# Filter rows repeated in memory and skewed by their load; the next batch normalised by ScalarE within the query stages

**Trace summary.** The page is one execution under the profiler, slowest core; times in us unless marked ns, Lnnn a source line. Parts: engine busy times, 40 slices in busy tenths (PEclk is TensorE's granted clock), DMA queues, the critical chain, the costliest instruction groups (busy, mean ns, idle before and its releaser), DMA issues. The chain is left out here.

```text
span 6608.7 us, 98868 instructions
## 1 busy us (share of the span) xinstructions
PE 6349.4 (96%) x33540; PEld 2802.4 (42%) x33540; DVE 5241.7 (79%) x6957; ACT 2926.2 (44%) x3826; POOL 3704.6 (56%) x2011
## 2 busy tenths in 40 slices
PE   6999999999999999998799999999999999999899
PEld 3433344433334443333244444444444444444344
DVE  6666776666777666675599999999999999998787
ACT  3444544444444444443454444444444444444111
POOL 2565555555555556553466766766666666666000
PEclk9999999999999999999899999999999999999999
DMA  4222222322222232222222222222222222222677
GB/s 128 71 66 61 51 68 69 73 68 63 57 62 67 70 73 65 61 42 53 71 73 87 80 71 86 81 72 85 81 74 83 81 76 81 82 79 70 159 183 174
DMA packets 698905, 528.38 MB, mean 80 GB/s; under 512 B 497456, under 2 KB 598320, under 8 KB 698480
## 3 DMA queue, kind: packets, MB, share of 16 engines
q1 hardware_dynamic: 698480, 522.47, 29.7%
HBM read 306.35 MB, written 148.34 MB: 69 GB/s over the span
## 5 line engine op out<-in xcount | busy, mean ns | idle before, releaser
L1114 POOL TENSOR_TENSOR c_z<-c_z 128x1024 f32<-128x1024 f32 (+1 forms) x512 | 1096.5, 2142 | 845.5 <-DVE c_z L1389 825.1
L440 POOL TENSOR_TENSOR a_base<-a_base,a_probs 128x1024 f32<-128x1024 f32 x512 | 1209.9, 2397 | 631.6 <-PE a_ps L568 556.7
L775 DVE TENSOR_REDUCE a_max<-a_ps 128x1 f32<-128x512 f32 x2048 | 1320.0, 684 | 190.8 <-PE a_ps L480 187.7
L1177 PE MATMUL c_y<-c_u_hi,c_toe 128*128 128x512 f16 x3584 | 1359.7, 379 | 7.0 <-DVE c_z L1389 4.7
L1178 PE MATMUL c_y<-c_u_lo,c_toe 128*128 128x512 f16 x3584 | 1359.6, 379 | 0.0
L1179 PE MATMUL c_y<-c_u_hi,c_toe 128*128 128x512 f16 x3584 | 1359.4, 379 | 0.0
L697 ACT ACTIVATE a_probs<-a_score 128x1024 f32<-128x1024 f32 x768 | 771.3, 1023 | 533.3 <-PE a_score L556 470.4
L1389 DVE TENSOR_TENSOR c_z<-c_y,c_cT 128x512 f32<-128x512 f32 x1024 | 679.6, 682 | 178.1 <-PE c_y L1179 173.3
L1268 ACT ACTIVATE c_u_hi<-c_u 128x1024 f16<-128x1024 f32 x512 | 539.9, 1054 | 600.8 <-DVE c_u L1363 591.4
L1381 DVE TENSOR_TENSOR c_u_lo<-c_u,c_u_hi 128x1024 f16<-128x1024 f32 x512 | 761.0, 1496 | 3.0 <-ACT c_u_hi L1268 3.0
L480 PE MATMUL a_ps<-a_ks,a_qs 96*128 96x512 f16 x2048 | 748.6, 383 | 3.3 <-DVE a_max L775 1.1
(11 more groups left out here) (158 smaller groups left out, 9491.2 us busy)
## 6 DMA issues: line engine op xcount, KB each, us to landing
c_toe<-toeplitz_halves SPq DMA_DIRECT2D x64, 704.0 KB, 5.6
a_xin<-in_x SPq DMA_DIRECT2D x64, 512.0 KB, 4.7
a_xres<-in_x SPq DMA_DIRECT2D x32, 1024.0 KB, 5.9
a_qs<-a_qk_hi SPq DMA_DIRECT2D x512, 64.0 KB, 2.0
x_rows<-a_xres SPq DMA_DIRECT2D x32, 1024.0 KB, 4.4
c_xr<-x_rows SPq DMA_DIRECT2D x64, 512.0 KB, 7.0
c_cT<-in_ctx_T SPq DMA_DIRECT2D x64, 512.0 KB, 3.7
c_cr<-in_ctx SPq DMA_DIRECT2D x64, 512.0 KB, 5.1
```

The lines of the kernel that those rows point to most:

```text
L440: nc.gpsimd.tensor_tensor(base[:, g % 2, heads, :], base[:, g % 2, heads, :], block_of(g, t)[:, heads, :], ALU.add).then_inc(added, 1)
L775: nc.vector.reduce_max(maxima[:, g % 2, chunk, c:c + 1], bank[:, :], AX_X).then_inc(freed, 1)
L1114: nc.gpsimd.tensor_tensor(zz[:, :, 0:width], zz[:, :, 0:width], zz[:, :, width:2 * width], ALU.add).then_inc(tree_step, 1)
L1177: nc.tensor.matmul(out[:, :], w_hi, hi[:, cols], start=first, stop=False, skip_group_check=True)
```

**Starting point.**

| what | value |
|---|---|
| time, median of 3 runs | 6607.71 us |
| the profiled execution | 6610.6 us, its span 6608.7 us |
| TensorE busy | 6349.4 us (96%) |
| VectorE, ScalarE, GpSimd busy | 5241.7, 2926.2, 3704.6 us |
| TensorE busy, 300 to 3300 us / 3600 to 6100 us | 2836.59 of 3000 / 2499.09 of 2500 us |
| TensorE busy, 3000 to 3050 us / 3050 to 3100 / 3100 to 3150 / 3150 to 3200 | 49.33 / 38.62 / 31.60 / 42.79 of 50 us |
| granted clock in the same four stretches | 1.00 / 0.93 / 0.84 / 0.92 |
| normalise on VectorE, 128x1024 (line 744) | median 1.28 us; ScalarE's high half of the same size (line 628) 1.04 us |
| load of the Toeplitz blocks, 704 KB | 5.6 us from issue to landing |

**Task.**

```python
def reference(x, skip, ctx, Wq, Wk, Wv, memory, memory_norm, memory_weight, k, weight, weight_scale, bias):
    # x, ctx: (16, 512, 1024) f32; Wq (1024, 1024); Wk, Wv (256, 1024); k: (64, 1024)
    def attn(x):                       # 4 x 8 heads of 32, keys and values shared by 4
        q, kk, v = x @ Wq.T, x @ Wk.T, x @ Wv.T
        a_dot = softmax(q_heads @ k_heads.T / sqrt(32)) @ v_heads
        sigma = elu(q.reshape(b, s, 4, 256))
        a_mem = sigma @ memory / (sigma @ memory_norm)
        w = sigmoid(memory_weight)
        return a_dot * (1 - w) + a_mem * w
    def xattn(v):                      # 64 channels x 8 heads, along the 1024 columns
        kv = v[:, :, :, None, :] * ctx[:, :, None, :, :]
        y = causal_convolution(kv, k) + kv * skip      # by FFT in the reference
        return einsum('bhijl,bhil->bhjl', y, ctx)
    def ffn(x):
        scale = max(max(abs(x)) / 448, 1e-7)
        return einsum('bsi,oi->bso', float8_e4m3(x / scale), weight * weight_scale) + bias
    x = x + attn(layernorm(x))
    x = x + xattn(layernorm(x))
    return x + ffn(layernorm(x))
```

**Patch.** The filter is written to memory as 128 equal, unshifted rows, high and low halves beside each other (960 KB for a channel, where 704 KB of shifted blocks stood). The load takes each row one element further left, in two transfers instead of one. In attention the four normalisations of the next batch leave VectorE for ScalarE, one in each of q0 to q3 (q3 and q4 for the first batch), between relu and the high half of the sum; two of the high halves (xn_hi) move to that same place. GpSimd makes -mean * rstd with one more small operation. VectorE's low halves (xn_lo) in q2 and q3 now wait for GpSimd's sum of that stage. Semaphores and names follow.

```diff
 BN_AT = {"k0": (0, 1), "k1": (2, 3)}
-NORM_AT = {"q0": (0, 1), "q1": (2, 3)}
-HI_FIRST = {"q4": 0, "q5": 1, "v0": 2, "v1": 3}
+NORM_AT = {"q0": (0,), "q1": (1,), "q2": (2,), "q3": (3,)}
+HI_FIRST = {"q4": (0,), "q5": (1,), "v0": (2,), "v1": (3,)}
 LO_FIRST = {"q5": 0, "q6": 1}
-HI_AT = {"q1": 0, "q2": 1, "v0": 2, "v1": 3}
+HI_AT = {"q1": (0,), "q2": (1,), "v0": (2,), "v1": (3,)}
...
+        nmean = stats[:, 0, 0, 0:NS]
...
                     if not has_next and 2 <= g < 2 + TOE_AHEAD:
-                        copy_toeplitz(sp, k_pad, toeplitz, toe_done, g - 2)
+                        copy_filter(sp, k_pad, k_rows, rows_done, g - 2)
...
             def norm_scale(n):
 
-                pool.wait_ge(stats_done, n + 1)
+                pool.wait_ge(stats_done, 2 * n + 2)
                 nc.gpsimd.tensor_tensor(rstd[:, :], veps[:, :], mhalf[:, :], ALU.pow).then_inc(rstd_done, 1)
+                pool.wait_ge(rstd_done, 2 * n + 1)
+                nc.gpsimd.tensor_tensor(veps[:, :], nmean, rstd[:, :], ALU.mult).then_inc(rstd_done, 1)
...
+            def normalised(n, st):
+
+                act.wait_ge(rstd_done, 2 * n + 2)
+                nc.scalar.activation(xin[:, st, :], xin[:, st, :], ACT.Identity, bias=veps[:, st:st + 1], scale=rstd[:, st:st + 1]).then_inc(norm_done, 1)
...
+                def prepare(stage):
+                    for st in (NORM_AT if has_prev else NORM_FIRST).get(stage, ()):
+                        normalised(b + 1, st)
+                    for st in (HI_AT if has_prev else HI_FIRST).get(stage, ()):
+                        xn_hi(b + 1, hi_of[st], st)
...
                             nc.scalar.activation(rq[:, t % 2, :], bank, ACT.Relu, scale=1.0 / (XN_S * W_S)).then_inc(eq_done, 1)
+                            if has_next:
+                                prepare(stage)
                             sigma_hi(t)
-                    if has_next and stage in (HI_AT if has_prev else HI_FIRST):
-                        st = (HI_AT if has_prev else HI_FIRST)[stage]
-                        if st == 2:
-                            act.wait_ge(sum_done, 8 * (b + 1))
-                        xn_hi(b + 1, hi_of[st], st)
+                    elif has_next:
+                        act.wait_ge(sum_done, 8 * (b + 1))
+                        prepare(stage)
...
                     nc.vector.tensor_scalar(veps[:, :], mv[:, :, 1], LN_EPS, None, ALU.add).then_inc(stats_done, 1)
+                    nc.vector.tensor_scalar(nmean, mv[:, :, 0], -1.0, None, ALU.mult).then_inc(stats_done, 1)
...
                         for st in (BN_AT if has_prev else BN_FIRST).get(stage, ()):
                             bn(b + 1, st)
-                        for st in (NORM_AT if has_prev else NORM_FIRST).get(stage, ()):
-                            normalise(b + 1, st)
                         if stage in (LO_AT if has_prev else LO_FIRST):
                             st = (LO_AT if has_prev else LO_FIRST)[stage]
+                            dve.wait_ge(sum_done, b * 8 + i + 1)
                             xn_lo(b + 1, lo_of[st], hi_of[st], st)
...
-def copy_toeplitz(sp, k_pad, toeplitz, toe_done, h):
-
-    for at, width, dst in ((P, K_T * P, 0), (P + D + P, K_S * P, K_T * P)):
-        row = k_pad[h, 0, at:]
-        shifted = bass.AP(row.tensor, row.offset, [[K_W, 2], [-1, P], [1, width]])
-        sp.dma_start(toeplitz[h, :, :, dst:dst + width].rearrange("p n e -> n p e"), shifted).then_inc(toe_done[h % 4], 16)
+def copy_filter(sp, k_pad, k_rows, rows_done, h):
+
+    row = k_pad[h, 0, :]
+    repeated = bass.AP(row.tensor, row.offset, [[0, P], [1, 2 * K_W]])
+    sp.dma_start(k_rows[h], repeated).then_inc(rows_done[h % 4], 16)
+
+
+def skewed(k_rows, h, at, width):
+
+    row = k_rows[h, 0, at:]
+    return bass.AP(row.tensor, row.offset, [[2 * K_W - 1, P], [K_W, 2], [1, width]])
...
             def load_filter(h, q):
-                sp.wait_ge(toe_done[h % 4], 32 * (h // 4 + 1))
-                sp.dma_start(toe[:, q, :, :], toeplitz[h]).then_inc(t_in[q], 16)
+                sp.wait_ge(rows_done[h % 4], 16 * (h // 4 + 1))
+                for at, width, dst in ((P, K_T * P, 0), (P + D + P, K_S * P, K_T * P)):
+                    sp.dma_start(toe[:, q, :, dst:dst + width], skewed(k_rows, h, at, width)).then_inc(t_in[q], 16)
...
-                pe.wait_ge(t_in[q], pair_count(h, q))
+                pe.wait_ge(t_in[q], 2 * pair_count(h, q))
...
-    toeplitz = nc.dram_tensor("toeplitz_halves", [NHC, P, 2, (K_T + K_S) * P], F16).ap()
+    k_rows = nc.dram_tensor("filter_rows", [NHC, P, 2 * K_W], F16).ap()
```

More of the change, by code:

```diff
@@ L130, with attention_phase @@
 CHUNKS = [4, 0, 1, 2, 3, 5]
-def attention_phase(nc, x, W_T, memory, memory_norm, memory_weight, k, ident, ident_in, k_pad, toeplitz, toe_done, head_sums, x1, nb):
+def attention_phase(nc, x, W_T, memory, memory_norm, memory_weight, k, ident, ident_in, k_pad, k_rows, rows_done, head_sums, x1, nb):
     with ExitStack() as ctx:
@@ L740, in bn @@
                     nc.vector.tensor_scalar(veps[:, :], mv[:, :, 1], LN_EPS, None, ALU.add).then_inc(stats_done, 1)
+                    nc.vector.tensor_scalar(nmean, mv[:, :, 0], -1.0, None, ALU.mult).then_inc(stats_done, 1)
             def normalise(n, st):
-                dve.wait_ge(rstd_done, n + 1)
+                dve.wait_ge(rstd_done, 2 * n + 2)
                 nc.vector.tensor_scalar(xin[:, st, :], xin[:, st, :], mv[:, st, 0:1], rstd[:, st:st + 1], ALU.subtract, ALU.mult).then_inc(norm_done, 1)
@@ L908, with conv_phase @@
 W_ORDER = [4, 5, 6, 7, 0, 1, 2, 3]
-def conv_phase(nc, x1, ctx_in, ctx_T, k_pad, toeplitz, toe_done, skip, ident, group_in, x2, absmax, moments, weight_T, weight_scale, w_hi, w_lo, nh):
+def conv_phase(nc, x1, ctx_in, ctx_T, k_pad, k_rows, rows_done, skip, ident, group_in, x2, absmax, moments, weight_T, weight_scale, w_hi, w_lo, nh):
     NL = D // P
@@ L1068, in channel @@
                 if h + TOE_AHEAD < nh:
-                    copy_toeplitz(sp, k_pad, toeplitz, toe_done, h + TOE_AHEAD)
+                    copy_filter(sp, k_pad, k_rows, rows_done, h + TOE_AHEAD)
                 if not has_next:
@@ L1723, in decoder_layer @@
     k_pad = nc.dram_tensor("filter_halves", [NHC, 2, K_W], F16).ap()
-    toeplitz = nc.dram_tensor("toeplitz_halves", [NHC, P, 2, (K_T + K_S) * P], F16).ap()
+    k_rows = nc.dram_tensor("filter_rows", [NHC, P, 2 * K_W], F16).ap()
     with (
[L1726 to L1729, removed]
+        nc.semaphore("rows_done0") as rows_done0,
+        nc.semaphore("rows_done1") as rows_done1,
+        nc.semaphore("rows_done2") as rows_done2,
+        nc.semaphore("rows_done3") as rows_done3,
         nc.sbuf_tensor("ident", [P, P], F32) as ident,
     ):
-        toe_done = [toe_done0, toe_done1, toe_done2, toe_done3]
-        attention_phase(nc, x, W_T, memory, memory_norm, memory_weight, k, ident, ident_in, k_pad, toeplitz, toe_done, head_sums, x1, B)
+        rows_done = [rows_done0, rows_done1, rows_done2, rows_done3]
+        attention_phase(nc, x, W_T, memory, memory_norm, memory_weight, k, ident, ident_in, k_pad, k_rows, rows_done, head_sums, x1, B)
         with (
@@ L1739, in decoder_layer @@
         ):
-            conv_phase(nc, x1, context, context_T, k_pad, toeplitz, toe_done, skip, ident, group, x2, absmax, moments, weight, weight_scale,
+            conv_phase(nc, x1, context, context_T, k_pad, k_rows, rows_done, skip, ident, group, x2, absmax, moments, weight, weight_scale,
                        w_hi, w_lo, NHC)
```

**Forecast.** TensorE was taken to bound the kernel, with only its idle time in attention able to move. The terms -29 - 4 - 6 - 2 + 1 = -40 us gave 6568 us, range 6555 to 6590 us.

**Effect.** Change in run time: -0.73%.

The changed kernel takes 6562.01 us (median of 4 runs, 6558.54 to 6562.57), the kernel before 6609.95 us beside it (6604.26 to 6614.39). The ratio is 0.9927, 95% interval 0.991 to 0.9944: 48 us less.

A forecast was written before the change was run, and what follows sets the result against it.

The forecast's parts named there:

- The main mechanism: Last attention batch: 128 rows outermost let the filter copy use all engines, mrow lands near when needed; 29 us less.
- its three larger terms: Attention: filter copies 29 us with 4 us of clock, 14 batches 6 us, first batch 2 us, all gains.
- the theory: Few engines slow the filter copy: rows outermost give about 6571 us, repeated rows with halves outermost about 6618 us.
- that term: Last attention batch: 960 KB copied in about 8 us, taking back 10 of each 11.3 us wait for mrow, 29 us.
- The clock term: Last attention batch: the clock that falls to 0.84 around the waits for mrow recovers, about 4 us less.
- The convolution: Convolution: TensorE is full, 2499.09 us of 2500, so shorter or longer transfers buy nothing.
- Attention, the later batches: q4 of 14 batches: qk_lo about 2 us sooner, xn_lo waits some 1.5 us; net 0.45 us each, 6 us.
- Attention, the first batch: First attention batch: VectorE sheds four normalisations, 2 us less.
- The start: Start of the kernel: GpSimd's extra small operation costs 1 us.

The follow-up runs named there:

- the attention part alone: Kernel before, with only the next batch's normalisations and some high halves moved to ScalarE and VectorE's low halves behind GpSimd's sum, Toeplitz copies as before: 6602.72 us.

**Why the prediction was right.**

**What was forecast and what came.** The forecast was 6568 us (6555 to 6590), faster, as 29 us from the filter copies, 4 us from the clock, 6 us from the later batches, 2 us from the first, less 1 us at the start. Measured were 6562.01 us against 6609.95, 47.9 us less. The main mechanism was right; that the sum of 40 us came so near is in part luck, as its three larger terms were off by 5 to 6 us each, not all in the same direction.

**The main cause.** It is the outermost dimension of the filter's copy in the last batch of attention, and with it how much of the sixteen DMA engines the copy uses. The copy of before had an outermost dimension of 2, ran at a share of 0.13 of the engines and some 45 GB/s for about 16 us, and held up a 4 KB transfer of maxima (mrow) behind it; TensorE stood still three times for 11.3 us, 34.0 us in all. With that copy's dimensions turned, so that 128 rows are outermost (in mirrored order, which makes the output wrong but moves the same bytes), the kernel took 6571.62 us instead of 6611.42, and the waits were gone. With the changed kernel's repeated rows written with the two halves outermost it took 6616.61 us, and the waits came back as 46.8 us. Both gave what the theory had said to within 2 us. That two engines carry the slow copy is inferred: the share of 0.13 is what two of sixteen would give (0.125), but the trace does not name the engines. The Trainium skill has the rule, in "DMA: Bandwidth & Descriptors", under "Why a DMA increments its semaphore by 16 and not by 1": the number of engines is the largest up to 16 that divides the slowest dimension of both sides. The traces of these four kernels agree, with 2 outermost at about 50 GB/s, and 128 at up to 256 GB/s (704 KB) and 424 GB/s (960 KB).

**The size of that term.** The forecast took back 10 of each 11.3 us (which is 30 us, not the 29 of the sum), because at the rate of the load of the Toeplitz blocks (704 KB in 5.6 us) the new copy was to take 8 us and leave mrow slightly late. It landed after 4.8 us, and the whole 34.0 us went. The clock term was 4 us; 39.1 us gained inside the last batch's head groups, less 34.0, leave 5.1 us, which are put down to the clock by subtraction. The granted clock of the stretches 3050 to 3100 and 3100 to 3150 us rose from 0.93 and 0.84 to 1.00. Together this term was 33 us and came out at 39.

**The convolution.** It was to gain nothing, since TensorE was busy 2499.09 of 2500 us there. From the first transpose of the convolution to the first matmul of the last phase 2920.9 us became 2919.8, although the copies carried 960 KB instead of 704 and the loads came in two pieces.

**Attention, the later batches.** The chain was forecast step by step: ScalarE's new work fits into its wait for GpSimd; VectorE's low half of the queries and keys in stage q3 (qk_lo) comes sooner; its low half of the next batch (xn_lo) then waits about 1.5 us for GpSimd's sum; and the first maximum, for which TensorE waits, gains 0.45 us a batch. ScalarE's waits for the sum fell from 360.7 to 222.7 us, qk_lo came 2.07 us sooner, VectorE waited 1.46 us, and TensorE's wait fell from 2.17 to 1.66 us, by 0.51. From the first batch's product of values to the last one's the trace is 10.6 us shorter (2909.8 instead of 2920.4); the waits of 14 batches explain 7.3 (30.5 us before, 23.2 after), the other 3.3 us are spread too thinly to be assigned, and stay open. The term was 6 us and came out at 10.6. With the attention part alone the kernel took 6602.72 us, 8.7 us less than before. Which of its moves brings that, the normalisations or the high halves on ScalarE, was not tested apart. That VectorE's wait for the sum takes back most of the gain was shown by leaving it out of the changed kernel: 6542.73 us, with 7.4 us of these waits left of 23.2.

**Attention, the first batch: wrong.** The forecast had it 2 us shorter, since VectorE sheds four normalisations. Its first product of values was read out at 131.3 us instead of 128.0, so it became 3.3 us longer; with the attention part alone it was 132.3. The relief itself came: TensorE's wait of 1.44 us for a maximum in q4 is gone. The step that failed is that the forecast charged the new wait for the sum to the later batches and at nothing to the first, where it falls into q5 and q6 and maxima queue up behind xn_lo. There VectorE waited 1.37 us for the sum, one wait of TensorE grew from 1.07 to 2.53 us and another from 0.2 to 1.6. TensorE's waits for maxima up to 150 us, 9.8 us before, are 11.3 after. Without the wait for the sum they were 8.4, and the first product of values was read out at 126.8 us, 1.2 us sooner than before. Most of the other 1.8 us is the clock. In two of the three profiles with this attention part TensorE ran at half speed after a wait of 2.53 us in q6; in the third it did not, and that batch was read out at 128.7 us. TensorE in q6 of the first batch of the changed kernel (start us, us, operation):

```profile
107.56 0.61 PE L483 MATMUL a_ps<-a_ks,a_qs 96*128 96x512 f16 x1 [2.53 <-DVE a_max L790]
107.97 0.63 PE L465 MATMUL a_score<-a_xT_hi,a_w_hi 128*128 128x512 f16 x1
108.39 0.64 PE L466 MATMUL a_score<-a_xT_lo,a_w_hi 128*128 128x512 f16 x1
...
110.84 0.38 PE L483 MATMUL a_ps<-a_ks,a_qs 96*128 96x512 f16 x1
111.06 0.38 PE L465 MATMUL a_score<-a_xT_hi,a_w_hi 128*128 128x512 f16 x1
```

Matmuls of 512 columns start every 0.42 us for some 3 us, then every 0.22 again: 1.2 and 2.4 GHz. These eight matmuls took some 1.5 us more than they would have at the later pace. The granted clock is 0.73 from 105 to 110 us. With the wait for the sum left out it was 1.00 there, after a wait of 1.07 us.

**The start.** The 1 us for GpSimd's extra small operation is not there: the operation takes 0.20 us, and TensorE's first matmul started at 40.99 us instead of 41.20.

**What to carry to other kernels.**

Read the outermost dimension of a transfer before its size: a copy that nothing waits for can still hold back a small one in the same queue that the busiest engine needs, and a DMA share of a tenth over many slices is the sign of it. When data is moved to please a layout, try the order of the dimensions alone first; here it gave 40 of the 48 us, though with mirrored rows, and the repeated rows were a way to have the order and the right data. A wait that spares a slower neighbour is worth its price only if the bottleneck waits for that neighbour, so follow the engine that is held back to the bottleneck as well, and charge the wait in every stage where it stands, the first batch too.

**What the runs showed of the hardware that was not expected.**

- A DRAM to DRAM copy of 960 KB over all engines lands in 5.8 us (the three of the last batch) and 7.1 us (median of 64), at the rate of a load into SBUF (704 KB in 5.6 us) or above it, though each of its 128 rows reads the same 7.5 KB. The two loads of 384 and 320 KB that follow it, skewed by one element a row, land in 4.3 and 5.4 us.
- Of the 14.4 us of the 4 KB transfer behind the slow copy 7.9 and 7.7 us were its issuing instruction in SyncE's queue, which takes 0.6 us behind the fast copy of the changed kernel. Why is open.
- GpSimd's 128x512 sum takes 1.26 us alone, 1.76 us beside VectorE's normalisation of 128x1024 and 2.18 us beside its scalar_tensor_tensor of two SBUF inputs, which itself takes 1.22 us in both cases. The normalisation itself takes 0.81 us alone and 1.76 when it starts during the sum; the 1.28 us of the table is the middle between the two. "SBUF — State Buffer" of the Trainium skill, under "SBUF: two separate sides", says that a VectorE operation with two SBUF inputs and a GpSimd operation that reads SBUF share a port pair, which the one that starts first holds for its whole length. The 2.18 us agree: the sum starts 0.16 us after xn_lo, whose remaining 1.06 us and the 1.26 us alone make 2.3.
- One wait of 2.53 us was followed by about 3 us at the lower clock in two profiles out of three; in the third, after a wait of 2.54 us at the same place, the clock stayed at 1.00.
